# Expert numbers of four tiles loaded as one 32-bit word and taken apart by shifts

**Profile.** One profiled execution on the slowest core, in us unless ns is written; L12 is line 12 of the kernel. 1 busy time (PEld: TensorE's weight loads), 2 busy tenths in 40 slices (PEclk: granted clock), 3 DMA queues, 4 the chain that ended last, 5 costly groups with the idle time before them and its releaser, 6 DMA issues. The chain is left out here.

```text
span 662.9 us, 22717 instructions
## 1 busy us (share of the span) xinstructions
PE 532.4 (80%) x8307; PEld 441.1 (67%) x8307; DVE 528.4 (80%) x1599; ACT 450.1 (68%) x1397; POOL 431.8 (65%) x852
## 2 busy tenths in 40 slices
PE   3789778999999999999999999863078887888881
PEld 1566666776776777777777777742078887887781
DVE  4789969898898998988988988956256777677771
ACT  3678776877878778788778778752056665666560
POOL 3611948888778787687687687576426566566663
PEclk9989889999999999999999999985579999999996
DMA  8978801111121121111111111110234445554320
GB/s 223 273 257 290 256 11 34 47 56 26 51 60 26 45 59 34 45 49 37 52 34 49 54 27 36 51 17 35 92 82 109 109 114 112 105 115 101 80 61 1
DMA packets 94286, 54.95 MB, mean 83 GB/s; under 512 B 48074, under 2 KB 90477, under 8 KB 94178
## 3 DMA queue, kind: packets, MB, share of 16 engines
q1 hardware_dynamic: 75882, 27.50, 18.3%
q0 software_dynamic: 5984, 13.13, 6.1%
q10 hardware_dynamic: 12312, 12.87, 5.9%
HBM read 17.78 MB, written 27.55 MB: 68 GB/s over the span
## 5 line engine op out<-in xcount | busy, mean ns | idle before, releaser
L767 ACT ACTIVATE pr<-bS,nmax 128x128 f32<-128x128 f32 x512 | 139.0, 381 | 54.5 <-DVE nmax L928 54.5
L687 POOL DMA_INDIRECT out<-ysum,rows x91 | 100.0, 1099 | 79.0 <-DVE ysum L1120 56.9
L928 DVE TENSOR_REDUCE nmax<-bS 128x4 f32<-128x512 f32 x128 | 81.7, 679 | 2.3 <-PE bS L1196 2.2
L1107 DVE CAST staged<-staged 128x512 f16<-128x512 f32 x91 | 42.7, 469 | 44.5 <-ACT staged L845 40.4
L674 POOL DMA_INDIRECT slots<-pay,slot x64 | 64.4, 1006 | 19.0 <-issue 16.9
L1225 PE MATMUL bT<-ident,pr 128*128 128x128 f32 x512 | 69.9, 279 | 7.2 <-ACT pr L767 7.2
L1109 DVE TENSOR_TENSOR staged<-staged 128x512 f16<-128x512 f32 x91 | 63.0, 692 | 3.1
L845 ACT ACTIVATE staged<-bQ,bcols 128x128 f32<-128x128 f32 x124 | 35.5, 368 | 43.8 <-PE bQ L352 43.8
L1225 PEld LDWEIGHTS bT<-ident,pr 128*128 128x128 f32 x512 | 57.6, 143 | 9.4 <-ACT pr L767 9.4
L352 PE MATMUL bQ<-staged,experts 128*128 128x128 f16 x372 | 26.6, 222 | 28.0 <-issue 20.2
L629 POOL TENSOR_SCALAR ve<-mv 128x4 f32<-128x4 f32 x15 | 3.5, 235 | 69.3 <-DVE mv L969 69.3
(11 more groups left out here) (272 smaller groups left out, 2041.9 us busy)
## 6 DMA issues: line engine op xcount, KB each, us to landing
slots<-blank ACTq DMA_DIRECT2D x5, 1496.0 KB, 6.2
rows<-slots SPq DMA_DIRECT2D x22, 264.0 KB
slots<-blank ACTq DMA_DIRECT2D x3, 1632.0 KB, 11.0
adj<-in_adj SPq DMA_DIRECT2D x32, 128.0 KB, 2.4
xs<-in_x SPq DMA_DIRECT2D x7, 512.0 KB, 6.6
staged<-slots SPq DMA_TRANSPOSE x91
out<-ysum,rows POOLq DMA_INDIRECT x91, 2.4
staged<-in_L_ffn_W SPq DMA_DIRECT2D x1, 1024.0 KB
```

Of the source, the lines that this page charges most:

```text
L687: nc.gpsimd.indirect_dma_start(flat, bass.IndirectOffsetOnAxis(rows[i // SET % SETS][:, i % SET, D:D + 1].bitcast(U32), 0), ysum[k][:, :], ...
L767: last = nc.scalar.activation(pr[l][r][:, j, a, :], bS[j][:, a * T:(a + 1) * T], ACT.Exp, bias=nmax[l][r][:, j, a:a + 1])
L928: nc.vector.tensor_reduce(nmax[l][r][:, j, :], bS[j][:, :].rearrange("p (a k) -> p a k", k=T), axis=AX.X, op=ALU.max, negate=True).then_in ...
L1107: nc.vector.tensor_copy(hg_hi[i % HIDDEN][:, :, :], hg[i % 2][:, :, :]).then_inc(H_hi, 1)
```

**Old kernel.**

- median of 3 runs: 668.0 us (666.57 to 668.06)
- profiled execution: 664.64 us, span 662.9 us
- mean granted TensorE clock: 0.950
- TensorE matmul busy: 532.4 us (80%)
- VectorE busy: 528.4 us (80%)
- ScalarE busy: 450.1 us (68%)
- GpSimd busy: 431.8 us (65%)

**Computes.**

```python
def reference(x, adj, ...):
    x = x + gnn(layernorm(x), adj, ...)     # two layers of 4-head attention under the mask adj, one output product
    x = x + ffn(layernorm(x), ...)
    return x

def ffn(x, Wg, bg, W1, b1, W2, b2):         # 8 experts, 128 -> 256 -> 128, two per row
    gate_scores = x @ Wg + bg
    _, idx = jax.lax.top_k(gate_scores, 2)
    mask = jax.nn.one_hot(idx, 8).sum(axis=-2)
    h = gelu(einsum('td,edh->teh', xf, W1) + b1[None])
    y = einsum('teh,ehd->ted', h, W2) + b2[None]
    return einsum('ted,te->td', y, mask)
```

**Change tried.** The table holds one byte per tile, `E * first + second`, made by one VectorE instruction. A register load fetches a 32-bit word with the bytes of four tiles. At each tile the two numbers are shifted and masked out of the word and copied into registers.

```diff
-        packed = sb("packed", [1, -(-TILES // PACK) * PACK, 2], U8)
+        WORDS = -(-TILES // PACK)
+        packed = sb("packed", [1, PACK * WORDS], U8)
+        words = packed[:, :].bitcast(I32)
+        ALL_SIX_BITS = 0x3F3F3F3F
...
             if i % PACK == 0:
-                at = packed[0:1, i:i + PACK, :].rearrange("p a b -> p (a b)")
-                _, held["loaded"] = nc.values_load_multi_w_load_instructions(
-                    at, engines=[eng], min_val=0, max_val=E - 1,
-                    skip_runtime_bounds_check_because="numbers of experts, or zero, as this program wrote them")
-            return held["loaded"][2 * (i % PACK):2 * (i % PACK) + 2]
+                held["word"] = eng.value_load(words[0:1, i // PACK:i // PACK + 1], min_val=0, max_val=ALL_SIX_BITS)
+            at = 8 * (i % PACK)
+            return [eng.snap((held["word"] >> k) & (E - 1), min_val=0, max_val=E - 1) for k in (at + 3, at)]
...
-                    columns = [(e * 4 * NC, c) for e in numbers(ENGINE.Activation, held, i) for c in range(NC)]
+                    columns = [(e * 4 * NC, c) for e in numbers(act, held, i) for c in range(NC)]
...
-                nc.vector.memset(packed[:, :, :], 0).then_inc(tab_set, 1)
+                nc.vector.memset(packed[:, :], 0).then_inc(tab_set, 1)
                 dve.wait_ge(tab_set, 1)
                 dve.wait_ge(tab_in, 16)
-                nc.vector.tensor_copy(packed[:, 0:TILES, :], tab[:, :, 1:3]).then_inc(tab_set, 1)
+                nc.vector.scalar_tensor_tensor(out=packed[:, 0:TILES], in0=tab[:, :, 1], scalar=float(E), in1=tab[:, :, 2],
+                                               op0=ALU.mult, op1=ALU.add).then_inc(tab_set, 1)
...
-                    chosen[i] = numbers(ENGINE.PE, held, i)
+                    chosen[i] = numbers(pe, held, i)
```

**Estimate beforehand.** The prediction took TensorE's loop over 91 tiles, with its register-load stall at every fourth tile, to bound the kernel. Its terms summed as 668.0 - 28 - 1 + 2 = 641 us, range 634 to 652.

**Effect.** The kernel now needs 2.6% less time.

| | before | after |
|---|---|---|
| median | 667.29 us (4 runs) | 650.47 us (4 runs) |
| span of the profiled execution | 662.9 us | 648.0 us |
| ratio | | 0.9742, 95% interval 0.9719 to 0.9764 |
| first tile to last tile on TensorE | 481.62 to 645.56, 163.9 us | 480.87 to 630.69, 149.8 us |

The kernel is 2.6% faster. All of the difference lies in the loop over tiles; from the last tile's first layer to the end both take 17.3 us.

What follows compares the result with a forecast made beforehand.

Steps and rivals of the forecast that it cites:

- The stall at every fourth tile is the register load: Tile loop: the 1.48 us lost per group of four comes from loading eight registers, not the ScalarE activation it is booked to.
- On both engines: Tile loop: the load of eight registers comes at every fourth tile on both TensorE and ScalarE.
- One load in eight is left, so seven eighths of 1.48 us go, 28 us: Fourth tiles of the loop: 1.3 us saved at each of 22 boundaries, 28 us.
- Shifts and masks are hidden: Each tile, each engine: two shifts, two masks and two copies added in the sequencer, counted as hidden inside the 1.45 us.
- The way to a slower kernel: TensorE's sequencer has no room: six instructions add 0.4 us to each of 91 tiles, 38 us, 677 us; slower given 0.04.
- About 1 us at the start: Loop start, where TensorE begins 2.5 us after the table's cast ends: about 1 us saved.
- VectorE and GpSimd lose their slack, 2 us in all: Tile loop, stalls gone: VectorE at 1.33 us and GpSimd at 1.45 us a tile raise the pitch slightly, 2 us back.
- The milder rival of the forecast: Tile loop: transposing loads, without the stall to catch up in, set a group of 6.5 us: 651 us; no separate chance.
- the main sum: Whole kernel: 668.0 us less 28 and 1, plus 2 given back, gives 641 us.

**Why the kernel became faster, and why by less than the forecast sum.**

**The main cause.** TensorE's queue filled eight registers with one load instruction of 1.98 us before every fourth tile and stood still for most of it. The change fills one register in 0.31 us. The pitch at a fourth tile fell from 2.92 to 1.82 us, 24.4 us in 22 places. That the number of registers does it was shown by a kernel with the new table, the shifts and the masks in which the load brings eight words instead of one: at 17 of the 22 places its load takes 1.98 us again and the pitch is 3.21 us, and it took 661.3 us, 0.9977 (0.9957 to 0.9998) of the time before. At the other five, where the first word lies at a multiple of 16 bytes in the table, the load takes 0.60 us and the pitch is 1.85 us. With four words the load took 1.01 us, or 0.34 at such places. Away from them bytes or words made no difference.

**"The stall at every fourth tile is the register load."** Right, from the period, the pitch and the idle time on both engines. The idle time was booked to a ScalarE activation that had long ended (for the tile at 497.14 us, that of the tile three before it, over by 493.41; the forecast had said two before); it was the load that stood between. The load's own duration could have been read ahead of the forecast, from the view of its line: 1.98 us, on a queue whose instructions count in no busy time.

**"On both engines."** The loads are on both, the stall is on one. With TensorE alone changed the kernel took 648.5 us (0.9734 of the time before, interval 0.9664 to 0.9805), with ScalarE alone 663.2 us (0.9963, interval 0.9903 to 1.0024). At one fourth tile of the kernel before, ScalarE's load begins at 524.29 us, when its activations are in the queue, and ends at 526.20, while its next activation began at 527.15, when TensorE's result was there; its 1.72 us of idle time came from waiting for TensorE.

**"One load in eight is left, so seven eighths of 1.48 us go, 28 us."** The term that was mis-sized. There were 23 load instructions before and 23 after; what fell is the number of registers in each. A load has a fixed part: one register takes 308 ns and each further one 239. Beside it the changed call checks the value at run time, 0.15 + 0.03 us and the gaps between. So 1.10 us went at a fourth tile and not 1.3, 24.4 us and not 28. With the check taken out, an undisturbed fourth tile comes after about 1.53 instead of 1.80 us: most of what stayed goes with the check. But the load, the check and the decoding stand one behind the other on the queue, and what shows is what the matmuls already in the queue do not cover, so the check is not the only part.

The Trainium skill, on its page "Runtime: NRT & Kernel Launch", section "Instruction fetch mechanics", gives a register load as about 200 ns per register "even for bulk", speaking of the register traffic that the runtime adds to a kernel. The loads here are the kernel's own, from SBUF; each further register took 239 ns where the first word did not lie at a multiple of 16 bytes in the table, so the size agrees roughly. Where it did, four words took 337 ns together, and there the measurement differs from that sentence.

**"Shifts and masks are hidden."** Right at three tiles of four, wrong at the fourth. Three operations of 36 ns per tile are new on TensorE's queue (the forecast had counted six), and a tile without a wait still takes 1.45 us. Behind the load, though, nothing is left to hide them: in the kernel that loads eight words without a check, a load of 1.98 us as before the change came with a pitch of 3.21 instead of 2.92 us, and the decoding is the difference on the queue. The forecast had put these 0.29 us at nothing. The way to a slower kernel, with 0.4 us per tile for the decoding, did not come about.

**"About 1 us at the start."** Right. From the end of the instruction that writes the table to the first tile it was 2.46 us (479.16 to 481.62) and is 1.45 (479.42 to 480.87). The table came 0.26 us later in the execution after the change, so the first tile starts 0.75 us earlier.

**"VectorE and GpSimd lose their slack, 2 us in all."** Here the forecast failed in its size and in the engine. 10.2 us were given back, and nearly all of it at SyncE's queue, which requests the transposed rows. It was idle for 17.9 us of 116 before; with the stall gone its requests follow each other at 1.64 us a tile, over the 1.54 us that TensorE would need (1.45, and 0.35 once in four). A request usually takes 1.25 us, but some take 2.0 to 2.6, and one of those reached TensorE as a wait of 1.44 us. With one of four of these loads left out the waits shrank to a single one of 0.5 us and the kernel took 638.2 us, 0.9635 (0.9619 to 0.9651) of the time before, with the work of VectorE and GpSimd unchanged. GpSimd has a small part: SyncE waited three times, 2.6 us in all, until scatters had landed before it could request residual rows, and one of these waits, of 1.0 us, stands ahead of a wait of 1.15 us on TensorE.

The milder rival of the forecast, that the transposing loads lose the stall in which they catch up and set 651 us, is closest in its mechanism; the main sum put that at nothing. That its time came out so near is partly luck: it named a limit of 6.5 us for each group of four tiles, and a group took 6.6 us, of which 0.35 us is TensorE's own rest at the fourth tile.

**The sum.** The forecast's terms, 28 + 1 - 2 = 27 us, gave 641 us; in the profiled executions they measured 24.4 + 0.75 - 10.2 = 14.9. The median of 650.5 us lies 9.5 us above the sum, near the upper end of the forecast range, which reached to 652 and so held the rival's 651 too.

**Two remedies that gained nothing clear.** Without the check, 0.27 us less at a fourth tile, the kernel took 0.9752 (0.9715 to 0.9788) of the time before against 0.9742 with it: the waits for rows grew from 7.3 to 11.0 us. With requests up to eight tiles ahead it took 0.9733 (0.9663 to 0.9804). In its profiled execution the loop took 145.3 us from first to last tile against 149.8, but started 4.2 us later, so a gain of a few us is possible and not shown. SyncE's queue was then idle for 0.4 us of 104: more room ahead takes out its pauses and does not make its requests shorter.

**What stays open.** Leaving out a fourth of the transposing loads takes away both their requests on SyncE and their transfers. That the queue is full was shown; whether its long requests come from the transfers behind them was not separated. Sharing the requests between two queues was not tried.

**What to carry to other kernels.**

An instruction that loads registers is counted in no busy time: look it up by its line, and price it by the registers that it fills, not by bytes: here 308 ns for the first and 239 for each further one, in one instruction. The same registers by separate instructions were dearer still. Small work placed behind such a load, as the decoding and the check here, is hidden only as long as the bounding engine still has work in its queue. Packing small numbers into one word and shifting them out on the queue was worth it where the load stands before the bounding engine's work; on ScalarE the old load had cost nothing that the comparison showed. Before crediting the removal of a periodic stall in full, add up each queue's pace without its gaps, the queue that only issues transfers too: SyncE's 1.54 us a tile was hidden at a pitch of 1.82 and became the limit at 1.6.

**What the runs showed of the hardware that was not expected.**

- A load of several 32-bit values is short when its first one lies at a multiple of 16 bytes from the table's start: eight words 597 ns against 1980 at other places, four words 337 against 1007, one word 308 at both. With the table laid out so that each load begins at such a place, four registers would cost about as much as one; no run had all its loads so. The load of eight bytes was never short (its minimum is 1921 ns), though every second one began at a multiple of 16 bytes.
- Separate loads are dearer than their durations: a load with its check was 0.30 + 0.15 + 0.02 us, but seven of them added 4.67 us to the pitch, 0.67 us each.
- After the pause of 4.8 us that these separate loads made, TensorE's granted clock was 0.50 for the next stretch (553.0 to 555.5 us) where it had been 1.00 before, and the tile behind took 2.72 us instead of 1.45. Pauses of 1.2 to 1.6 us, in the kernel before, left the granted clock at 1.00 from 500 to 640 us.
- A transposing request takes 1.17 to 1.25 us on SyncE's queue, but in every kernel whose requests were counted some take 1.6 to 2.7 us, 12 of 91 before the change and 18 after.
